# x loaded by channel, another opening, and the residual added by TensorE in a recurrent mixer with routed experts

**Profile.** How to read it: one execution, slowest core, us unless ns; L and a number is a source line. 1 busy time by engine, 2 the same in 40 slices (tenths; PEclk the granted TensorE clock), 3 DMA queues, 4 the chain that set the end, 5 groups by cost and what they waited for, 6 DMA issues and landing times.

```text
span 693.0 us, 14687 instructions
## 1 busy us (share of the span) xinstructions
PE 629.8 (91%) x4555; PEld 581.2 (84%) x4555; DVE 459.1 (66%) x1051; ACT 378.3 (55%) x690; POOL 334.1 (48%) x322
## 2 busy tenths in 40 slices
PE   7999999999977778999999999999999999999900
PEld 5787888878864567999999999999999999999900
DVE  4879999999998565555646465566575565555334
ACT  3566685585765223646463636375564646464417
POOL 6112037546546768229257374357384366131335
PEclk9999999999989789999999999999999999999965
DMA  8610221421324645532633525323516322331267
GB/s 245 169 32 0 92 92 63 138 85 54 108 92 152 223 156 150 160 58 38 175 47 124 94 46 154 64 49 119 96 29 177 55 42 42 53 46 17 35 197 309
DMA packets 53309, 70.61 MB, mean 102 GB/s; under 512 B 5482, under 2 KB 46900, under 8 KB 53076
## 3 DMA queue, kind: packets, MB, share of 16 engines
q1 hardware_dynamic: 31012, 43.24, 19.0%
q0 software_dynamic: 13216, 17.09, 14.0%
q10 hardware_dynamic: 8976, 8.82, 4.8%
HBM read 40.86 MB, written 29.06 MB: 101 GB/s over the span
## 4 chain that ended last, share of the span: by engine, by line
PE 71%; DVE 11%; issue 6%; ACT 5%; DMA 3%; POOL 2%; SPq 0%; DVEq 0%; ACTq 0%; POOLq 0%
PE y_ps L884 27%; PE hT_ps L875 26%; PE vr_ps L705 6%; PE k_ps L705 5%; ACT zz L1137 2%; PE xT_ps L893 2%; PE wo_ps L713 2%; DVE o_all L1225 2%; POOL records_dram L611 2%; PE small_ps L727 1%; DMA recs<-records_dram 1%; DVE xl L1301 1%; PE xT_ps L775 1%; PE xT_ps L696 1%; DVE nd L1232 1%
## 5 line engine op out<-in xcount | busy, mean ns | idle before, releaser
L875 PE MATMUL hT_ps<-xTh,wx 128*128 128x256 f32 x1120 | 208.2, 284 | 3.0 <-DVE aTl L1195 2.7
L649 POOL DMA_INDIRECT x_dram<-y_sb,dest x70 | 108.6, 1551 | 195.2 <-DVE y_sb L1212 117.7
L884 PE MATMUL y_ps<-wx,aTh 128*128 128x256 f32 x1088 | 190.9, 279 | 2.3 <-DVE y_sb L1212 2.3
L875 PEld LDWEIGHTS hT_ps<-xTh,wx 128*128 128x128 f32 x1120 | 175.5, 190 | 3.6 <-DVE aTl L1195 3.6
L1195 DVE TENSOR_TENSOR aTl<-hT_ps,aTh 128x512 fp32r<-128x512 f32 x140 | 93.5, 689 | 123.0 <-ACT aTh L1098 120.8
L884 PEld LDWEIGHTS y_ps<-wx,aTh 128*128 128x128 f32 x1088 | 165.4, 189 | 2.7 <-issue 2.7
L875 PE MATMUL hT_ps<-xTl,wx 128*128 128x256 f32 x560 | 157.3, 281 | 0.0
L884 PE MATMUL y_ps<-wx,aTl 128*128 128x256 f32 x544 | 151.7, 279 | 0.0
L1092 ACT ACT_TABLE_LOAD x33 | 42.3, 1283 | 161.4 <-PE hT_ps L875 159.8
L1092 ACT ACTIVATE hT_ps<-hT_ps,b_c 128x256 f32<-128x256 f32 x280 | 113.7, 469 | 23.7 <-PE hT_ps L875 21.1
L611 POOL DMA_INDIRECT records_dram<-rec,slot_i x64 | 77.4, 1209 | 64.7 <-DVE slot_i L1351 34.1
(11 more groups left out here) (198 smaller groups left out, 845.3 us busy)
## 6 DMA issues: line engine op xcount, KB each, us to landing
staging<-in_L_ffn_W SPq DMA_DIRECT2D x16, 1024.0 KB
recs<-records_dram ACTq DMA_DIRECT2D x33, 261.0 KB, 3.4
xin<-in_L_attn_x SPq DMA_DIRECT2D x16, 256.0 KB, 4.3
xres<-in_L_attn_x SPq DMA_DIRECT2D x16, 256.0 KB, 3.2
x_dram<-rec SPq DMA_DIRECT2D x16, 256.0 KB, 3.4
zz<-x_dram SPq DMA_DIRECT2D x8, 512.0 KB, 7.6
out<-zz SPq DMA_DIRECT2D x8, 512.0 KB, 4.4
records_dram<-pad_rec SPq DMA_DIRECT2D x8, 261.0 KB, 3.9
```

The source lines that it names most:

```text
L649: pool.indirect_dma_start(sums, bass.IndirectOffsetOnAxis(ap=dest[t.slot][:, h:h + 1], axis=0), y_sb[t.slot][:, h, :], None, bounds_check= ...
L875: ins = pe.matmul(hT_ps[b][:, f, :], wx[:, s, part, off:off + P], xpart[t.slot % 2][:, cc, :], start=k == 0, stop=k == len(terms) - 1)
L884: ins = pe.matmul(y_ps[h], apart[t.slot % 2][:, fc, h * P:(h + 1) * P], wx[:, s, part, off:off + C], start=k == 0, stop=k == len(terms) - 1)
```

**Old kernel.**

- median of 3 runs: 688.1 us (687.56 to 694.36)
- the profiled execution: 694.94 us, span 693.0 us
- mean granted TensorE clock: 0.954 of full speed
- busy, share of the span: PE 91%, VectorE (DVE) 66%, ScalarE (ACT) 55%, GpSimd (POOL) 48%
- chain that ended last: PE 71%, DVE 11%, issue 6%, ACT 5%, DMA 3%

**Computes.**

```python
# x: [2, 2048, 256]; 8 experts, 256 -> 1024 -> 256, top 2
xx = jnp.pad(x, ((0, 0), (1, 0), (0, 0)))[:, :-1, :]
xk = x * time_mix_k + xx * (1.0 - time_mix_k)     # xv, xr likewise
k, v, r = xk @ Wk.T, xv @ Wv.T, xr @ Wr.T
rwkv = sigmoid(r) * wkv(time_decay, time_first, k, v)   # stabilised scan over t
x = layernorm(x + rwkv @ Wo.T)
# experts: logits, the two best, softmax of the two
scores, idx = top_k(x @ Wg + bg, 2)
h = x @ W1[e] + b1[e]; a = gelu(h) if e % 2 == 0 else silu(h)
y = a @ W2[e] + b2[e]
x = layernorm(x + sum over the two of softmax(scores) * y)
```

**Change tried.** x comes in a second time as an array laid out by channel, and the constants and b1 as columns; these layouts are made ahead of the launch. The chunk and the step before it are loaded together into `xt`, from which ScalarE and VectorE make the halves, one operation each, and TensorE no longer turns x, the constants or b1. ScalarE's high halves of the weights take the mix factor as the scale of the activation, and VectorE's low halves recompute the scaled weight. The first chunk's halves are made per channel half, and the first projection waits for each half by itself. The product with Wo is followed in the same bank by a product of the identity with the rows of x; there are two such banks, statistics and normalisation read them, and VectorE's additions are gone. x1 is turned through one bank, its two channel halves on either side of r's projection. In step 0 ScalarE does the halves of chunk 2 and the reciprocal before the gates of chunk 1. The core of the diff:

```diff
-        xT_ps = ps("xT_ps", [P, CC, N], phase_a)
+        xT_ps = ps("xT_ps", [P, N], phase_a)
+        wo_0 = ps("wo_0", [P, TH, C], phase_a)
...
-        wo_ps = ps("wo_ps", [P, TH, C], phase_a)
+        wo_ps = [wo_0, ps("wo_1", [P, TH, C], phase_a)]
...
+        def load_turned(sp, c):
+
+            skip = 1 if c.number == 0 else 0
+            for b in range(B):
+                sp.dma_start(xt[c.slot][:, :, b, skip:TC + 1],
+                             xT[b].rearrange("(c p) t -> p c t", p=P)[:, :, c.number * TC - 1 + skip:(c.number + 1) * TC]).then_inc(xt_in[c.slot], 16)
...
-            load_chunk(sp, xin[0], x, plain(0), xin_in[0])
-            for n, row in enumerate([m.rearrange("a b (c p) -> (a b c) p", p=P) for m in (mix_k, mix_v, mix_r)] +
-                                    [v.rearrange("(c p) -> c p", p=P) for v in (decay, first)]):
-                sp.dma_start(const_rows[n * CC:(n + 1) * CC, :], row).then_inc(consts_in, 16)
-
+            sp.dma_start(consts_c[:], columns).then_inc(consts_in, 16)
             load_matrix(0, wkT)
             load_matrix(1, wvT)
             load_matrix(2, wrT)
+            load_turned(sp, plain(1))
...
-            idle_products(6, vr_ps[0][:])
-            pe.wait_ge(consts_in, 5 * 16)
-            pe.transpose(small_ps[:, 256:256 + 5 * CC], const_rows[:], ident[0:5 * CC, 0:5 * CC]).then_inc(consts_turned, 1)
...
+            idle_products(16, vr_ps[0][:])
...
             def out_project(c, b):
                 for h in range(TH):
                     for cc in range(CC):
-                        ins = pe.matmul(wo_bank(c, b)[:, h, :], mixed[:, cc, b, h * P:(h + 1) * P], wo[:, cc, :],
-                                        start=cc == 0, stop=cc == CC - 1)
+                        pe.matmul(wo_ps[b][:, h, :], mixed[:, cc, b, h * P:(h + 1) * P], wo[:, cc, :], start=cc == 0, stop=False)
+                    ins = pe.matmul(wo_ps[b][:, h, :], ident[:], xres[c.slot][:, b, h, :], start=False, stop=True)
                 ins.then_inc(wo_done, 1)
...
             def project_out(c, n):
+                if c.number == 0 and n == 0:
+                    pe.wait_ge(gate_in, 48)
                 if n == 0:
...
+                    pe.wait_ge(xres_in[c.slot], c.turn(16 * B, 16 * B))
+                after(pe, x1_done, (c - 1).upto(J, (n + 1) * TH))
                 pe.wait_ge(mixed_done, c.upto(B, n + 1))
                 out_project(c, n)
...
                         if routed.exists:
-                            transpose_x1(routed)
+                            transpose_x1(routed, 0)
...
                         if ahead.exists:
                             project_r(ahead)
+                        if routed.exists:
+                            transpose_x1(routed, 1)
                         if behind.exists:
                             project_out(behind, 1)
                         score_rows(routed)
...
-                    if (i + 2).exists:
-                        transpose_x(i + 2)
...
             def upper_weights(n):
-                act.wait_ge(scaled[n], 2 * CC)
-                act.activation(wq[:, n, :, 0, :, :], wscaled_of(n), ACT.Copy).then_inc(w_hi, 1)
+                if n == 0:
+                    act.wait_ge(setup_dve, 1)
+                act.wait_ge(weights_in[n], 16)
+                for cc, a, factor in parts():
+                    act.activation(wq[:, n, a, 0, cc, :], raw_matrix(n, cc), ACT.Identity,
+                                   scale=factor[:, n, cc:cc + 1]).then_inc(w_hi, 1)
...
-                if (i + 1).exists and i.number >= 0:
+                if i.number == 0:
+
+                    upper_halves(i + 2)
+                    inverse(i)
+                    act.preload_act_table(ACT.Sigmoid)
                     gates(i + 1)
-                    act.preload_act_table(ACT.Ln)
...
+                dve.wait_ge(xh_done, c.upto(1))
                 after(dve, v_done, (c - 2).upto(CC))
-                if not c.fixed or c.number > 0:
-                    dve.wait_ge(xl_done, (c - 1).upto(CC + 1))
-                    dve.tensor_copy(xl[c.slot][:, :, :, 0:1],
-                                    xl[1 - c.slot][:, :, :, TC:TC + 1].bitcast(F32)).then_inc(xl_done, 1)
-                for cc in range(CC):
-                    dve.tensor_tensor(xl[c.slot][:, cc, :, 1:TC + 1], xT_ps[:, cc, :].rearrange("p (b t) -> p b t", b=B),
-                                      xh[c.slot][:, cc, :, 1:TC + 1].bitcast(F32), ALU.subtract).then_inc(xl_done, 1)
+                rows = lambda a: a[:].rearrange("p c b t -> p (c b) t")[:, :, 0:TC + 1]
+                dve.tensor_tensor(rows(xl[c.slot]), rows(xt[c.slot]), rows(xh[c.slot]).bitcast(F32), ALU.subtract).then_inc(xl_done, 1)
...
             def statistics(c):
-                dve.wait_ge(res_done, c.upto(2))
+
                 for j in range(J):
-                    dve.bn_stats(stats[:, j, :], xres[c.slot][:, j // TH, j % TH, :]).then_inc(bn_done, 1)
+                    if j % TH == 0:
+                        dve.wait_ge(wo_done, c.upto(2, j // TH + 1))
+                    dve.bn_stats(stats[:, j, :], wo_ps[j // TH][:, j % TH, :]).then_inc(bn_done, 1)
...
-            def add_residual(c, b):
-                dve.wait_ge(wo_done, c.upto(2, b + 1))
-                if b == 0:
-                    dve.wait_ge(xres_in[c.slot], c.turn(16 * B, 16 * B))
-                dve.tensor_tensor(xres[c.slot][:, b], wo_bank(c, b), xres[c.slot][:, b], ALU.add).then_inc(res_done, 1)
```

More of the change, by code:

```diff
@@ L81, in upto, with build @@
         return self.m * (self.every * each) + (self.off * each + n)
-def build(nc, x, decay, first, mix_k, mix_v, mix_r, wkT, wvT, wrT, woT, w1, b1, w2, b2, wgT, bg, out):
+def build(nc, x, wkT, wvT, wrT, woT, w1, w2, b2, wgT, bg, xT, columns, b1_columns, out):
     B, T, C = x.shape
@@ L193, in build @@
         rec = [sb(f"rec{n}", [P, J, REC], F32, phase_a) for n in range(RECS)]
-        xin = [sb(f"xin{n}", [P, B, TH, C], F32, phase_a) for n in range(2)]
+        xt = [sb(f"xt{n}", [P, CC, B, TC + 2], F32, phase_a) for n in range(2)]
         xres = [sb(f"xres{n}", [P, B, TH, C], F32, phase_a) for n in range(2)]
@@ L281, in build @@
         setup_act, setup_dve = sem("setup_act"), sem("setup_dve")
-        scaled = [sem(f"scaled{n}") for n in range(3)]
+        first_xh, first_xl = sem("first_xh"), sem("first_xl")
         w_hi, w_lo = sem("w_hi"), sem("w_lo")
-        xin_in = [sem(f"xin_in{n}") for n in range(2)]
+        xt_in = [sem(f"xt_in{n}") for n in range(2)]
         xres_in = [sem(f"xres_in{n}") for n in range(2)]
-        xT_done, xh_done, xl_done = sem("xT_done"), sem("xh_done"), sem("xl_done")
+        xh_done, xl_done = sem("xh_done"), sem("xl_done")
         k_done, r_done, v_done, v_out, gate_out = sem("k_done"), sem("r_done"), sem("v_done"), sem("v_out"), sem("gate_out")
@@ L306, in build @@
         piece_hi, piece_lo = sem("piece_hi"), sem("piece_lo")
-        bias1_in, bias1_turned = sem("bias1_in"), sem("bias1_turned")
+        bias1_in, first_clear = sem("bias1_in"), sem("first_clear")
         rec_in = [sem(f"rec_in{n}") for n in range(RING)]
@@ L401, in phase_b_may_start, with raw_matrix, parts @@
                 eng.wait_ge(x1_out[n], users(n) * B * 16)
[L403 to L415, removed]
-                for cc in range(CC):
-                    eng.tensor_scalar(wscaled_of(n)[:, a, cc, :], src[:, cc * C:(cc + 1) * C], factor[:, n, cc:cc + 1], 0.0,
-                                      ALU.mult, ALU.add).then_inc(scaled[n], 1)
+        def raw_matrix(n, cc):
+            return wraw[n][:].rearrange("p c b t -> p (c b t)")[:, cc * C:(cc + 1) * C]
+        def parts():
+            return [(cc, a, (unmix_c, mix_c)[a]) for cc in range(CC) for a in range(2)]
         block = ctx.enter_context(nc.Block())
@@ L472, in step @@
                 if c.exists and (c - 2).exists:
-                    sp.wait_ge(xT_done, (c - 2).upto(CC))
-                    load_chunk(sp, xin[c.slot], x, c, xin_in[c.slot])
+                    sp.wait_ge(xl_done, (c - 2).upto(1))
+                    load_turned(sp, c)
                 if (i - 2).exists:
@@ L539, in _ @@
             pool.memset(limit[:, 1:E], 0.0).then_inc(made, 1)
-            pool.memset(xh[0][:, :, :, 0:1].bitcast(F32), 0.0).then_inc(xh_done, 1)
-            pool.memset(xl[0][:, :, :, 0:1].bitcast(F32), 0.0).then_inc(xl_done, 1)
+            pool.memset(xt[0][:, :, :, 0:1], 0.0).then_inc(first_clear, 1)
             pool.memset(pad_rec[:, 0:C], 0.0).then_inc(padded, 1)
@@ L704, in project @@
                 for n, (cc, now, part, xpart) in enumerate(terms):
+                    if c.number == 0 and mat == 0 and oc == 0 and n % (len(terms) // CC) == 0:
+                        pe.wait_ge(w_lo, 2 * (cc + 1))
+                        pe.wait_ge(*((first_xl, cc + 1) if cc < CC - 1 else (xl_done, 1)))
                     ins = pe.matmul(out_ps.rearrange("p (b t) -> p b t", b=B), wq[:, mat, now, part, cc, oc * P:(oc + 1) * P],
```

(151 more changed lines are left out.)

20 lines of the change are left out of this document (3 added, 17 removed).

**Forecast.** The prediction took TensorE to bound the shorter chunk step. Its savings, 7 + 1 + 3.4 + 0.5 = 12 us, taken from 688 us, left 676 us; it predicted 677 us, with a range of 670 to 684 us.

**Outcome.** New time over old: 1.0062, so slower.

The changed kernel takes 695.9 us (median of 20 runs, 694.35 to 697.74 us) where the kernel before takes 691.94 us in the same comparison (20 runs, 687.56 to 694.97 us): 1.0062 of the time before, with a 95% interval of 1.0046 to 1.0078. It is slower, by 0.6%. The profiled execution took 694.35 us. It was the fastest of the changed kernel's runs, while the one profiled before had been among the slowest of its own (694.94 us), so these two traces end 0.4 us apart although the medians differ by 4.0 us.

A forecast was written before the change was run, and what follows sets the result against it.

The forecast's parts named there:

- 7 of them in the chunks: In the chunks of the first part: a shorter step bounded by TensorE, 1.0 us a chunk, over seven chunks 7 us.
- the price of the products: On TensorE in each chunk: four identity products cost 0.9 us (11.3 / 48 x 4) against 1.2 us for eight turns.
- TensorE's chunk before: In the chunks: TensorE stays near 23 us at full clock, with part of each second chunk at a lower grant.
- VectorE's relief: In the chunks: VectorE loses two residual additions, 1.3 us a chunk; low halves cost about the same; the x wait goes.
- The opening: Before the first projection: start near 7.7 us instead of 11.1 us, held by sixteen idle products, so 3.4 us less.
- the earlier reciprocal of the first chunk: In the opening: the reciprocal of chunk 0 comes earlier and gives perhaps 0.5 us.
- The microsecond behind the last chunk: Behind the last chunk: VectorE's own chain loses the additions once more, about 1 us less.
- The way named for slower: In eight chunks: held output banks or x1's single bank make TensorE wait some 2 us each, 699 us; slower by over 1% 0.07.

The follow-up runs named there:

- the second pair of profiles: Both kernels, unchanged, each profiled once more: 694.31 us for the kernel before and 699.14 us for the changed kernel.

**Why the prediction was wrong.**

**The forecast.** 677 us, 670 to 684 us, faster by over 1% at 0.73: some 12 us saved, 7 of them in the chunks (the eight stretches of 256 time steps in which the first part runs). The kernel got slower, 691.9 to 695.9 us, by 4.0 us, a ratio of 1.0062 (1.0046 to 1.0078). The forecast stood on the first three runs of the kernel before, with 688.1 us; in 20 runs it has 691.9 us, and these 3.8 us of the miss are not the change's.

**The main cause: in the chunks TensorE sets the time, and the change gave it more work.** At full clock TensorE works 24.8 of a 25.15 us chunk before the change. The residual as products with the identity costs it 1.73 us a chunk (four products of 0.43 us), and the turns of x (its transposes) that it is spared had cost 0.94 us. The full-clock chunk grew from 25.15 to 26.31 us. With the addition put back on VectorE and the rest of the change kept, the kernel took 689.4 us instead of 695.9 us; with identity products on rows of zeros added to the old kernel, and nothing else, it took 702.7 us instead of 691.8 us. This is why the gain did not come. It is not all of the loss: in the second pair of profiles, 5.0 us apart at the end, the changed kernel leads by 4.8 us at the fourth chunk, is 2.6 us behind at the end of the last, and loses the other 2.4 us just behind it.

**The step that failed: the price of the products.** The prediction took four products of 0.24 us, 0.9 us in all, against 1.2 us of turns, so that TensorE's work would shrink by a little. It had divided 11.3 us of output products by their 48 records; but each of these products, in full fp32, stands in the trace as two records, so there were 24 products of 0.47 us in those three chunks. In the chain at full clock the four products cost 1.73 us and the eight turns 0.94 us: plus 0.8 us where minus 0.2 us stood. The Trainium skill, on the page FP8 and Floating Point Precision, section TensorE Precision Notes, says that true FP32 takes four passes through the array; by that, an estimate, 256 columns take 4 x 256 / 2.4 GHz = 0.43 us, and the trace agrees, with 0.43 us for the two records of a product.

**And TensorE's chunk before.** The prediction put TensorE near 23 us at full clock, which left 2 us to win. The chain has it at work for 19.0 us from the start of k's projection to the end of x's turns, and with v's 5.6 us behind that for 24.6 us. The row that the prediction cites for a chunk at full clock has TensorE busy for 24.90 of 25.24 us. How the 23 us came about is not shown; without one of the two groups of output products, 1.73 us, the sum would be 22.9 us. With the right sum there was little to win while TensorE's work stayed the same, and nothing once it grew.

**VectorE's relief was real and bought next to nothing.** It lost the 1.3 us of additions in each chunk, as forecast. The time turned into waits for TensorE: 7.6 us for the output product ahead of the statistics and 4.8 us for the scores, from 65 to 200 us, where 0.6 us and nothing had stood. With VectorE's additions and the identity products both in place the kernel took 697.6 us, 1 to 2 us above the changed kernel, with intervals that overlap. VectorE's closing of a chunk did not shorten either: before, it began behind the turns of x, 6.2 us ahead of the next projection; now it begins behind the scores, 6.5 us ahead of it, since the choice of experts, which had run while TensorE turned x and ScalarE made its high halves, now waits for the scores and stands ahead of the low halves. The two together, 19.0 to 19.8 us and 6.2 to 6.5 us, make up the 1.2 us by which the full-clock chunk grew.

**The opening came out near its sum, but by other parts, which is luck.** Forecast were 3.4 us at the first projection, which was to start at 7.7 us, and 0.5 us for the earlier reciprocal of the first chunk. The start came at 8.75 us, a gain of 2.35 us, held by the sixteen idle products (whose result is not used) as foreseen, but these took 6.3 us. The lead then grew to 3.8 us at the second chunk's projection (25.62 against 29.45 us) and 4.7 us at the third's (42.50 against 47.20 us): in the old kernel TensorE turns x once in each of these stretches, which pushes the next product back by 0.8 us, and in the changed one it does not. The first division starts at 39.13 instead of 47.34 us, but from the third to the fourth projection the lead did not grow, so no gain from the earlier reciprocal is to be seen: the lead was 4.5 us there, against 3.9 us in the sum. The remaining chunks ate it: 0.8 us was left four chunks later in one pair of profiles; in the second pair a lead of 4.8 us had become a lag of 0.9 us.

**The microsecond behind the last chunk had the wrong sign.** Forecast was 1 us less, as VectorE's additions go there too. From the last normalisation to the last scores the changed kernel takes 8.75 us where the old one took 6.1 to 6.4 us. The turns of the second part's first block use the bank of the output product, which VectorE's addition used to free early and which ScalarE now normalises from; so they wait for the normalisation, VectorE makes that block's halves before the second is turned, and x1's second half comes behind. The four profiled executions with this wait have 8.75 to 8.9 us, the three without it 6.1 to 6.4 us; the change with this wait alone taken out was not run.

**The way named for slower was not what the chunks lost.** It was that TensorE would wait in each chunk for output banks held until ScalarE has normalised from them, or for the single bank of x1. In the chunks such waits do not show: from 65 to 205 us TensorE's waits are 1.5 us for the freeing of k's banks and 1.7 us for one division. With the addition back on VectorE the single bank for x1 was still in use, and the kernel took 689.4 us. Such waits come only behind the projections of the last chunk: one for an output bank, told above, and two for x1's bank of 0.8 us each, which do not lie in the chain that ended last.

**What stays open.** The old kernel's runs spread from 687 to 695 us, and both of its profiled executions lie between 694 and 695 us. So the traces tell of executions of the upper half, and what the quick ones of the old kernel do otherwise was not seen. Nor do they fix how much of the 2.4 to 2.6 us behind the last chunk reaches the end: all of it in the second pair, none in the first, where the first expert products behind it ran at full clock in the changed kernel (granted clock 1.00 from 250.7 to 256.0 us) and in good part at half in the old one (0.63 from 248.1 to 256.0 us).

**What to carry to other kernels.**

Before work is moved from one engine to another, add up both engines' chains for one step, from the same event to the same event; here TensorE stood at 24.8 us and VectorE at 24 us of 25 us, and relieving VectorE at TensorE's expense made the chunk longer. Price a new instruction by what a whole one of its kind takes in the chain, not by its count of records: one of these products in full fp32 is two records. When a stage is nearly balanced, taking work away from one engine gives no more than the distance to the next limit: without the products the chunk stopped at 25.5 us, with VectorE busy for 24.8 us of it. And look at the end of a pipeline by itself: a bank that is held longer made TensorE wait nowhere in the chunks, and lengthened the way behind the last one by 2.4 to 2.6 us.

**What the runs showed of the hardware.**

TensorE's clock fell to half (1.2 GHz) for stretches of 3.4 us in chunks in which the engine had no idle time at all: 27.18 of 27.18 us busy, mean clock 0.94; within one such chunk the granted clock is 0.51 from 137.67 to 141.10 us. Ahead of the slow stretch stood the sixteen score products with eight columns each (1.9 us), and v's projection behind them took 7.3 us instead of 5.6 us. In the old kernel, with the turns of x between scores and v, two of four chunks had such a stretch, in both profiles; in the changed kernel two of four and four of four, and four of four when VectorE added the residual beside identity products on zeros. That the missing turns bring it about was not tried. In the changed kernel a chunk with such a stretch is 0.7 to 1.0 us longer than one without. In the first pair of profiles both kernels have two of them, so they explain none of the 3.7 us lost there in four chunks; in the second pair the changed kernel has two more, some 1.7 us of the 5.7 us lost there.

In the opening the sixteen idle products, in bf16 and of 512 columns, took 6.3 us, 0.39 us each, although the engine was never idle among them and the profile gives the granted clock of that stretch as 1.00; one of k's products, of as many columns, takes 5.62 / 24 = 0.23 us at full clock.
